# Layer 2's gathered experts: up products in three one-pass halves, split on VectorE, and the next expert's rows turned in the first step

### What does this kernel compute?

```python
x = hidden_states.reshape(N, H)                       # N = 2048, H = 128
w_topk, e_topk = jax.lax.top_k(softmax(x @ Wr), 2)
buf = zeros((E, 512, H)).at[e_flat, pos].set(x_rep, mode='drop')
h = _rms(buf, norm_w[:, None, :])
gate = gelu(einsum('ech,ehf->ecf', h, Wg))            # F = 256
up = einsum('ech,ehf->ecf', h, Wu)
buf_out = einsum('ecf,efh->ech', gate * up, Wd) + buf
combined = x + (w_topk * buf_out[e_flat, pos] * keep).sum(1)
```

### Which lines change?

In layer 2 the rows and the up weights of an expert are each split into two halves of type float32r (a rounded copy, and what the rounding left), and each up product becomes three matmuls of halves. VectorE does the splitting, four operations for each expert, in the stream that also makes the products of gate and up. `turn_at` is 0 instead of 1 for this layer, so the next expert's rows are turned, scaled and split in the first of the two steps. The new buffers lie over storage that this stage doesn't use.

```diff
+        XHL1 = under("XHL1", 0, 4 * CAP[1])
...
+        SPLIT1 = 2 * HID[1] * P
+        WHL1 = XAL[:, 0:4 * SPLIT1].rearrange("p (k a n) -> p k a n", k=2, a=2)
+        X1HL = XHL1[:, :].rearrange("p (k a n) -> p k a n", k=2, a=2)
...
         def turn_at(l):
-            return max(1, STEPS[l] - 3)
+            return 0 if l == 1 else STEPS[l] - 3
...
                     elif n == 0:
-                        pe.wait_ge(xts_ready, E * r + e + 1)
-                        pe.wait_ge(ws_in[k], 16 * (E // 2 * r + (e - k) // 2 + 1) if isinstance(e, int) else 8 * (e - k) + 16 * (E // 2 * r + 1))
+                        pe.wait_ge(x1_split, e + 1)
+                        pe.wait_ge(w1_split, e + 1)
...
-                    rhs = XTS[:, k, cols]
-                    mm(PS[:, q, 0:tiles * P], WS[:, k, c * P:(c + 1) * P], rhs, start=True, stop=True)
-                    mm(PS[:, 2 + q, 0:tiles * P], WS[:, k, (H + c) * P:(H + c + 1) * P], rhs, start=True, stop=True).then_inc(e_up, 1)
+                    for bank, w in ((q, c * P), (2 + q, (H + c) * P)):
+                        acc = PS[:, bank, 0:tiles * P]
+                        mm(acc, WHL1[:, k, 0, w:w + P], X1HL[:, k, 0, cols], start=True, stop=False)
+                        mm(acc, WHL1[:, k, 0, w:w + P], X1HL[:, k, 1, cols], start=False, stop=False)
+                        op = mm(acc, WHL1[:, k, 1, w:w + P], X1HL[:, k, 0, cols], start=False, stop=True)
+                    op.then_inc(e_up, 1)
...
+                def split_weights1(e, k):
+                    dve.wait_ge(ws_in[k], 16 * ((e - k) // 2 + 1) if isinstance(e, int) else 8 * (e - k) + 16)
+                    w = WS[:, k, 0:SPLIT1]
+                    v.tensor_copy(WHL1[:, k, 0, :], w).then_inc(w1_hi, 1)
+                    dve.wait_ge(w1_hi, e + 1)
+                    v.tensor_tensor(WHL1[:, k, 1, :], w, WHL1[:, k, 0, :], ALU.subtract).then_inc(w1_split, 1)
+
+                def split_input1(e, k):
+                    dve.wait_ge(xts_ready, e + 1)
+                    x_e = XTS[:, k, 0:CAP[1]]
+                    v.tensor_copy(X1HL[:, k, 0, :], x_e).then_inc(x1_hi, 1)
+                    dve.wait_ge(x1_hi, e + 1)
+                    v.tensor_tensor(X1HL[:, k, 1, :], x_e, X1HL[:, k, 0, :], ALU.subtract).then_inc(x1_split, 1)
...
+                            if l == 1 and n == turn_at(l) and (k == 0 or more):
+                                split_input1(e0 + k + 1, 1 - k)
+                                split_weights1(e0 + k + 1, 1 - k)
                 if l == 3:
                     split(0, 0)
+                if l == 1:
+                    split_weights1(0, 0)
+                    split_input1(0, 0)
                 in_expert_pairs(dve, pair)
```

More of the change, by code:

```diff
@@ L147, in fused_decoder_kernel @@
         QTB = sb("QTB", [P, 2, P])
+        XHL1 = under("XHL1", 0, 4 * CAP[1])
+        assert 4 * CAP[1] <= 4 * 8 * KMAX
         PR = sb("PR", [P, 4, 8 * KMAX])
@@ L219, in fused_decoder_kernel @@
         w3_hi, w3_split, x3_hi, x3_split = sem("w3_hi"), sem("w3_split"), sem("x3_hi"), sem("x3_split")
+        w1_hi, w1_split, x1_hi, x1_split = sem("w1_hi"), sem("w1_split"), sem("x1_hi"), sem("x1_split")
         w2_halves, x2_halves = sem("w2_halves"), sem("x2_halves")
```

### Where does the old version spend its time?

One profiled execution on the slowest core, in us unless ns is written; L12 is line 12 of the kernel. 1 busy time (PEld: TensorE's weight loads), 2 busy tenths in 40 slices (PEclk: granted clock), 3 DMA queues, 4 the chain that ended last, 5 costly groups with the idle time before them and its releaser, 6 DMA issues.

```text
span 1074.3 us, 16845 instructions
## 1 busy us (share of the span) xinstructions
PE 860.2 (80%) x5170; PEld 686.8 (64%) x5174; DVE 564.8 (53%) x1417; ACT 442.1 (41%) x1053; POOL 406.7 (38%) x393
## 2 busy tenths in 40 slices
PE   6989998999979867499399995499899950089991
PEld 3767875999857744268156665377587850089891
DVE  4068884445438773021568887534488862033334
ACT  3555554666546433145134442122555520034440
POOL 2224442111113437266134434600444344726651
PEclk8799998999999958599689999599999985589996
DMA  9620000000030001153300000000000000122314
GB/s 323 222 79 1 0 1 1 1 0 0 1 147 1 2 5 50 42 151 92 109 1 1 0 0 1 1 1 0 1 1 0 1 1 32 46 75 92 104 53 128
DMA packets 31958, 47.38 MB, mean 44 GB/s; under 512 B 3591, under 2 KB 22363, under 8 KB 31140
## 3 DMA queue, kind: packets, MB, share of 16 engines
q1 hardware_dynamic: 27556, 39.57, 11.3%
q0 software_dynamic: 4352, 7.18, 2.1%
HBM read 29.57 MB, written 18.94 MB: 45 GB/s over the span
## 4 chain that ended last, share of the span: by engine, by line
PE 66%; DVE 11%; issue 10%; POOL 6%; ACT 3%; DMA 3%; another core or an unknown queue 1%; SPq 0%; POOLq 0%; DVEq 0%; ACTq 0%
PE PS L568 12%; PE PS L539 12%; PE PS L551 4%; PE PS L834 4%; PE PS L692 3%; PE PS L495 3%; POOL slots L1307 2%; PE PS L462 2%; PE PS L671 2%; PE PS L672 2%; PE PS L670 2%; POOL SM L1164 2%; PE PS L542 2%; PE PS L771 2%; PE PS L681 1%
## 5 line engine op out<-in xcount | busy, mean ns | idle before, releaser
L1222 POOL TENSOR_TENSOR PR<-PR,RI 128x616 f32<-128x616 f32 (+1 forms) x112 | 136.9, 1223 | 268.6 <-DVE RI L1448 268.6
L568 PE MATMUL PS<-VW,PT 128*128 (+5 forms) x1120 | 154.5, 285 | 14.6 <-ACT PT L969 9.8
L568 PEld LDWEIGHTS PS<-VW,PT 128*128 128x128 f32 (+2 forms) x1120 | 134.5, 192 | 27.4 <-issue 11.5
L1430 DVE TENSOR_REDUCE MX<-PS 128x8 f32<-128x616 f32 (+1 forms) x112 | 89.4, 798 | 109.5 <-PE PS L539 80.9
L967 ACT ACTIVATE PT<-PS 128x512 f32<-128x512 f32 x112 | 66.8, 596 | 165.7 <-PE PS L555 165.7
L539 PE MATMUL PS<-G,XTB 128*128 (+3 forms) x320 | 113.6, 464 | 2.2 <-DVE PR L1436 2.1
L1739 DVE TENSOR_TENSOR HS<-PS,GS 128x384 f32<-128x384 f32 (+2 forms) x80 | 41.8, 530 | 114.1 <-ACT GS L1101 113.9
L1323 POOL DMA_INDIRECT made<-YS,ID x72 | 71.0, 987 | 80.9 <-ACT YS L1112 57.7
L975 ACT ACTIVATE PR<-PR 128x616 f32<-128x616 f32 (+1 forms) x112 | 81.0, 723 | 26.8 <-DVE PR L1436 26.8
L1442 DVE TENSOR_REDUCE RS<-PR 128x8 f32<-128x616 f32 (+1 forms) x112 | 88.6, 791 | 4.9 <-ACT PR L975 1.7
L1436 DVE TENSOR_TENSOR PR<-PS,MX 128x616 f32<-128x616 f32 (+1 forms) x112 | 88.8, 793 | 0.1
(11 more groups left out here) (213 smaller groups left out, 1784.1 us busy)
## 6 DMA issues: line engine op xcount, KB each, us to landing
WS<-in_ew SPq DMA_DIRECT2D x8, 768.0 KB, 4.3
made<-XS SPq DMA_DIRECT2D x2, 2048.0 KB, 17.3
AW<-in_aw SPq DMA_DIRECT2D x2, 2048.0 KB, 7.7
RW<-made SPq DMA_DIRECT2D x16, 256.0 KB, 4.6
WS<-in_ew SPq DMA_DIRECT2D x8, 384.0 KB, 3.2
slots<-XS SPq DMA_DIRECT2D x1, 2580.0 KB, 22.1
XS<-slots SPq DMA_DIRECT2D x8, 322.5 KB, 3.7
slots<-XS SPq DMA_DIRECT2D x1, 2064.0 KB, 13.7
```

The lines of the kernel that those rows point to most:

```text
L568: op = mm(acc, PT[0:m, c, :], VW[0:m, batch_of(t), hf * 5 + c, :], start=(hf == 0 and c == 0), stop=end)
L1222: g.tensor_tensor(p, p, RI[:, q, :].unsqueeze(2).to_broadcast([P, 8, KEYS[l]]), ALU.mult).then_inc(prob_ready, 1)
L1430: v.tensor_reduce(MX[:, q, :], scored(q), AX.X, ALU.max).then_inc(max_ready, 1)
```

### What were the times without the change?

| | before |
|---|---|
| time, median of 3 runs | 1074.45 us (1073.78 to 1076.39) |
| the profiled execution | 1076.1 us, span 1074.3 us |
| busy over the span: TensorE, VectorE, ScalarE, GpSimd | 80%, 53%, 41%, 38% |
| experts of layer 2 in the span | about 444 to 500 us |
| TensorE's granted clock, 444 to 452 us | 0.54 |
| TensorE's granted clock, 452 to 500 us | 1.00 |
| one gelu (ScalarE), one product (VectorE), layer 2 | 597 ns, 692 ns |
| one turn's scaling into `XTS` (ScalarE) | 683 ns |
| one GpSimd store of outputs, start to next start | 1.28 us |

### What was expected?

TensorE set the pace, but VectorE's splits and wait for weights would lengthen the pairs: two middle pairs 2 x 2.1 us, first about 2.9, last 0.3, together 7.4 us. Predicted 1082.0 us, range 1078.0 to 1086.0.

### What happened to the run time?

The edit cost 1.2% of the run time.

| | before | after |
|---|---|---|
| time, median | 1074.12 us (1069.16 to 1076.39) | 1085.66 us (1079.79 to 1089.04) |
| after over before | | 1.0115, 95% interval 1.0075 to 1.0156 |
| the profiled execution | 1076.1 us, span 1074.3 us | 1079.79 us, span 1078.0 us |
| first rows begin to be scaled into `XTS` | 445.39 | 439.75 |
| the outputs' reading back begins | 505.28 | 509.16 |

The kernel is slower by 11.5 us by the medians, and by 1.15% by the ratio on record, which isn't the quotient of the two medians. The two profiled spans differ by only 3.7 us. The profiled execution of the changed kernel began the stage 5.6 us earlier; its clock in the first 30 us was 1.00 and the other's 0.85, and nothing that the diff touches runs there. What the two traces compare is therefore the stage: 69.4 us against 59.9, 9.5 us more. From the stage's end to the span's end both take 569 us.

What follows compares the result with a forecast made beforehand.

Steps and rivals of the forecast that it cites:

- The mechanism that was forecast: Layer 2 experts, second of a pair: in-order VectorE holds the second product until the next weights land; pair 14.2 us, not 12.1.
- splits done at 5.3 us, TensorE stalls 1.1 us; its last down product ends at 8.1: First expert of a layer 2 pair, counted from the pair's start; the next load is then requested at 8.25 us.
- a pair takes 14.2 us instead of 12.1: Middle pairs of layer 2's experts: splits and the wait for weights lengthen each by 2.1 us.
- The chain through the load: Second expert of a pair: load requested at 8.25 us, landed 11.4, split 12.5, product 13.2, last down products end 14.2.
- fast passes: TensorE's up products in layer 2: three passes of 0.23 us replace two of 0.43; a step takes 1.35 us, not 1.7.
- The first pair: First of layer 2's four pairs: about 2.9 us longer, as its first splits also stand ahead of the first product.
- The four operations: VectorE, each expert: copies of 0.40 us and subtractions of 0.66 us for rows and weights, 2.1 us, scaled from 640 columns.
- If the weights land before VectorE reaches them, a pair falls to about 11 us, and the kernel takes 1070 us: Strongest way to the other side, in layer 2's pairs: no VectorE wait for weights; the chance given for faster was 0.07.
- The last pair: Layer 2's last pair: loads nothing behind it, first outputs 0.3 us later; then GpSimd's eight stores set the end, as before.

### Why was the prediction right in its direction and too small?

The experts' stage is counted here from the scaling of the first rows to the reading back of the outputs. The eight experts run as four pairs, and the middle pairs are the second and the third. In the change the next expert's rows are turned in an expert's first step instead of its second; that is the early turn.

**The main cause.** The kernel became slower because the up weights are split on VectorE between the products of an expert's two steps: the next up products wait for the splits in a pair's first expert, and in the second the last down products wait for the load of weights, the weights' splits and the product behind them. With the weights' splitting and its wait both left out, the kernel took 1076.0 us instead of 1085.7, its ratio to the kernel before (1073.7 us) was 1.0013 (0.9984 to 1.0042), and the experts' stage took 61.7 us instead of 69.4; it had been 59.9. That is 7.7 of the 9.5 us by which the stage had grown. (This kernel uses the halves of the first two experts for all later ones.)

**The mechanism that was forecast.** The prediction held that VectorE, working in order, would hold back the second product until the next weights have landed, because they are requested only after the last down product of the expert before. The changed kernel's trace has that chain in every middle pair: request at 466.83, landed 3.10 us later, split, product, down products at 471.76.

**The step that failed: in a pair's first expert, "splits done at 5.3 us, TensorE stalls 1.1 us; its last down product ends at 8.1", and with it "a pair takes 14.2 us instead of 12.1".** Middle pairs took 15.8 and 15.8 us in one trace and 15.0 and 15.8 us in another, so 3.5 us more on average and not 2.1. The prediction counted 8.25 us from the pair's start to the request for weights, and 5.95 us from there to the pair's end. In these four pairs the request came after 9.5, 9.8, 8.6 and 9.8 us, and the rest took 6.2, 6.0, 6.5 and 6.1 us. The chain through the load was thus short by 0.25 us on average; the first expert's part was short by 1.15 us. The first pair took 2.1 and 2.5 us more than before, against 2.9 forecast. In sum the stage grew by 9.5 and 9.4 us, not 7.4, and the kernel by 11.5 us by the medians, not 7.5. Three things made the first expert's part longer:

- TensorE lost its clock. With 5 us of idle time in a pair, it went into the third pair at the lower of its two levels (granted 0.91 and 0.89 over that pair in the two traces, 1.00 over the same pair before): five or six fast passes at 0.43 us instead of 0.23, and a slower turn, some 1.4 us, so that the splits were done after 6.4 us. The Trainium skill, "TensorE: Matmul & The Clock Gate", section "HAM oscillation", tells of a kernel whose waits for loads cool the clock again in every tile. These traces agree in part: of three such waits in each, the clock fell behind the second only.
- In the second pair of the first trace, the copy of the row numbers, which stands ahead of the splits in VectorE's order, waited 0.62 us for stored outputs; the prediction has no such wait. TensorE's stall there was 2.2 us; in the other three pairs it was 0.9 to 1.3 us, near the 1.1 forecast.
- The splits were scaled a little too low. The four operations were put at 2.1 us; they took 2.2 us from the first's start to the last's end, and 2.5 us in that same second pair. The subtraction of 640 columns took 0.83 us, and scaling by columns gave 0.66 us for 512; measured were 0.69 to 0.74 us. The Trainium skill, "VectorE: DVE Perf Modes", section on the errata of operations that read SBUF, gives for a float32 addition of two tensors a fixed part and a part by columns, 691 ns for 512. The trace agrees, with 0.69 us for most of these subtractions.

In the one middle pair with neither the lower clock nor the numbers' wait, the splits were done after 5.1 us, and it took 15.0 us.

**The other step that failed: that the wait for weights is what costs.** "If the weights land before VectorE reaches them, a pair falls to about 11 us, and the kernel takes 1070 us": with the up weights loaded early, so that VectorE never waits for them, a pair took 15.1 us at the lower clock and 14.1 us at the full one, the kernel 1082.2 us and the stage 66.1 us. Against the kernel with neither wait nor splitting of weights (61.7 us), the wait alone added 1.2 us to the stage, which is not clear of the differences between traces; the splitting alone added 4.5 us, and both together 7.7 us. An estimate of the lower clock's part in the 4.5 us is 1 us, from the pairs of 15.1 and 14.1 us. The 2.0 us that only the two together add were not taken apart; the clock doesn't explain them, as it fell in one middle pair with the wait and without it.

**What the forecast did not see: the early turn closes a loop.** In the kernel before with the early turn alone, a pair took 13.0 us instead of 12.1. Its chain of waits goes round: outputs, GpSimd's stores, their landing, the row numbers that are copied only then, the load of rows, the turn, and the down products behind it. That loop is why leaving the weights' splitting out didn't bring a gain. With row numbers that don't wait for the stores, and the weights' splitting still left out, a pair took 11.4 and 11.6 us and the kernel 1069.3 us, a ratio of 0.9946 (0.9918 to 0.9974).

**What held.** A step of three fast passes for each product takes 1.39 us, against 1.35 forecast. The last pair is hardly longer up to the copy of its first outputs (7.6 and 7.8 us in the two traces against 7.6), and from there to the reading back of outputs both kernels take 12.6 us, by GpSimd's eight stores. The first weights are split while VectorE waits for the first rows: only the rows' split, 1.1 us, stands ahead of the first product, and that is one reason why the first pair's extra was smaller than forecast.

**Open.** The fast passes with the turn left in the second step were not run, nor was the whole change with row numbers that don't wait for the stores. How much the weights' splitting would cost without the loop is therefore not shown.

### What carries over to other kernels?

An operation put on an engine with idle time costs by its place in that engine's order: 2.2 to 2.5 us of splitting on a VectorE that had been idle for more than three quarters of the stage held up TensorE twice in a pair, because it stood between two products that TensorE needed. Ask of every wait put into such a stream which work behind it doesn't need what it waits for, and when the earliest moment is at which the load could be requested. And before moving a step earlier on the engine that sets the pace, follow what that step itself stands on: here the turn stood on a load, the load on row numbers, and these on stores of outputs that the turn now holds up.

### What did the runs show of the hardware?

TensorE's clock fell in a stage in which it was still busy for 11.1 of 16.1 us. The view of windows of the changed kernel, for its second and third pair (stretch, its length, busy time and instructions of each engine, granted clock, DMA share, GB/s):

```profile
457.00:473.08 16.08, 11.06 (x68) 9.44 (x68) 7.29 (x14) 4.84 (x8) 8.62 (x9) 0.99 0.39 117
473.08:488.89 15.81, 11.98 (x66) 10.07 (x65) 7.03 (x14) 4.90 (x8) 8.01 (x9) 0.91 0.38 116
```

In the kernel before the same pairs were granted 1.00. The fall came right behind TensorE's wait of 2.81 us for the product at 471.76; a second trace of the changed kernel has it at the same place, behind a wait of 3.20 us. Behind the same wait in the first and the third pair, 2.4 to 2.8 us, the clock stayed at its upper level. TensorE's busy time is higher in the third pair than in the second for the same work, and that is the lower clock, not more work.
